# First layer norm of a tile made one step ahead of its projections, in a transformer block

## The edit

The pipeline gets a stage `ta` in front: in step n the first norm is made of tile n, and the projections (`t0`) are those of tile n-1, so everything from t0 on is one step later in number. GpSimd's power and VectorE's statistics, variance and n1 now belong to `ta`. VectorE's statistics and variance keep their places in the step; n1 moves from before the reciprocal of the cumulative sum to behind the product qT. Eight steps, not six, are unrolled at the start of each batch, and the loops are one turn shorter each. The buffers are the same: n1 has one, which VectorE fills again once TensorE has transposed the tile before.

```diff
--- before.py
+++ after.py
@@ -107,7 +107,7 @@
     return Tile(step - back, pair + (off // 2 - pair.b), off % 2, batch)
 
 
-STAGES = 6
+STAGES = 7
 
 
 def over_tiles(eng, body, before={}):
@@ -118,7 +118,7 @@
             before[step]()
         body(*[fixed_tile(step - s) for s in range(STAGES)])
 
-    for step in range(0, 6):
+    for step in range(0, 8):
         fixed(step)
 
     def loop(first, end, batch):
@@ -128,10 +128,10 @@
                 step, pair = Count(eng, i, 2, r, regs), Count(eng, i, 1, 0, regs)
                 body(*[looped_tile(step, pair, s, batch) for s in range(STAGES)])
 
-    loop(3, TB // 2, 0)
-    for step in range(TB, TB + 6):
+    loop(4, TB // 2, 0)
+    for step in range(TB, TB + 8):
         fixed(step)
-    loop(TB // 2 + 3, NT // 2, 1)
+    loop(TB // 2 + 4, NT // 2, 1)
     for step in range(NT, NT + STAGES - 1):
         fixed(step)
 
@@ -401,7 +401,7 @@
             sp.wait_ge(s["const_done"], 1)
             sp.dma_start(slots[E * REGION:E * REGION + P, :], no_row[:, :]).then_inc(s["nobody_in"], 16)
 
-            def keep(t0, t1, t2, t3, t4, t5):
+            def keep(ta, t0, t1, t2, t3, t4, t5):
                 if t4:
                     ge(sp, s["h2T_d"], t4.n + 1)
                     sp.dma_start(h2T_dram[ds(t4.n, 1), :, :].rearrange("o p d -> p (o d)"),
@@ -422,7 +422,7 @@
                 sp.wait_ge(s["qT_d"], NT)
                 sp.wait_ge(s["att_mm"], NT)
                 load_group(1, 1)
-            over_tiles(sp, keep, {NT + 2: first_groups})
+            over_tiles(sp, keep, {NT + 3: first_groups})
             for g in range(2, EARLY):
                 load_group(g, g % 2)
 
@@ -515,9 +515,9 @@
             gp.affine_select(out=own_head[:, :, :], in_=own_head[:, :, :], compare_op=ALU.is_ge, fill=0.0, base=HD - 1,
                              pattern=[[HD, 8], [0, HD]], channel_multiplier=-1).then_inc(s["const_done"], 1)
 
-            def step(t0, t1, t2, t3, t4, t5):
-                if t0:
-                    ge_all(gp, (s["ln1_var_d"], t0.n + 1), (s["n1_d"], t0.n))
+            def step(ta, t0, t1, t2, t3, t4, t5):
+                if ta:
+                    ge_all(gp, (s["ln1_var_d"], ta.n + 1), (s["n1_d"], ta.n))
                     gp.tensor_tensor(ln1_rstd[:, :], ln1_var[:, :], minus_half[:, :], ALU.pow).then_inc(s["ln1_rstd_d"], 1)
                 if t3:
                     ge_all(gp, (s["ln2_var_d"], t3.n + 1), (s["n2_d"], t3.n))
@@ -756,7 +756,7 @@
                 pe.wait_ge(s["shared_in"], 48)
                 pe.wait_ge(s["row_d"], NT)
                 shared_up(0, 0, 1, 0)
-            over_tiles(pe, step, {NT + 4: first_up})
+            over_tiles(pe, step, {NT + 5: first_up})
             shared_up(0, 0, 1, 1)
 
             for g in range(1, EARLY):
@@ -993,14 +993,14 @@
 
             by_head = lambda a: a.rearrange("p (h c) -> p h c", h=HEADS)
 
-            def step(t0, t1, t2, t3, t4, t5):
-                if t0:
-                    dve.bn_stats(ln1_stats[:, :], x_of(t0.n)).then_inc(s["ln1_stats_d"], 1)
+            def step(ta, t0, t1, t2, t3, t4, t5):
+                if ta:
+                    dve.bn_stats(ln1_stats[:, :], x_of(ta.n)).then_inc(s["ln1_stats_d"], 1)
                 if t1:
                     ge(dve, s["q_exp_d"], t1.n + 1)
                     dve.tensor_reduce(q_sum[:, :], by_head(q_exp[:, :]), AX.X, ALU.add).then_inc(s["q_sum_d"], 1)
-                if t0:
-                    ge_all(dve, (s["ln1_stats_d"], t0.n + 1))
+                if ta:
+                    ge_all(dve, (s["ln1_stats_d"], ta.n + 1))
                     dve.bn_aggr(ln1_mv[:, :], ln1_stats[:, :]).then_inc(s["ln1_mv_d"], 1)
                 if t1:
 
@@ -1010,18 +1010,13 @@
                         so_far = 0.0 if t1.first else k_norm[:, 1 - t1.p, j, P - 1:P]
                         dve.tensor_tensor_scan(k_norm[:, t1.p, j, :], ones[:, :], kT[:, t1.p, j, :], so_far, ALU.mult, ALU.add)\
                             .then_inc(s["kn_d"], 1)
-                if t0:
-                    ge(dve, s["ln1_mv_d"], t0.n + 1)
-                    ge(dve, s["ln1_rstd_d"], t0.n)
+                if ta:
+                    ge(dve, s["ln1_mv_d"], ta.n + 1)
+                    ge(dve, s["ln1_rstd_d"], ta.n)
                     dve.tensor_scalar(ln1_var[:, :], ln1_mv[:, 1:2], EPS, None, ALU.add).then_inc(s["ln1_var_d"], 1)
                 if t1:
                     ge(dve, s["q_sum_d"], t1.n + 1)
                     dve.reciprocal(q_rec[:, :], q_sum[:, :]).then_inc(s["q_rec_d"], 1)
-                if t0:
-                    ge(dve, s["ln1_rstd_d"], t0.n + 1)
-                    ge(dve, s["nT_d"], t0.n)
-                    dve.tensor_scalar(n1[:, :], x_of(t0.n), ln1_mv[:, 0:1], ln1_rstd[:, :], ALU.subtract, ALU.mult)\
-                        .then_inc(s["n1_d"], 1)
                 if t1:
                     ge(dve, s["kn_d"], KD * t1.n + KD)
                     ge(dve, s["qT_d"], t1.n)
@@ -1092,6 +1087,11 @@
                     ge(dve, s["qm_d"], t1.n - 1)
                     dve.tensor_tensor(qT[:, t1.p, :, :], ps[:, A_BANK + 3, 0:D].rearrange("p (j t) -> p j t", j=KD), k_rec[:, :, :],
                                       ALU.mult).then_inc(s["qT_d"], 1)
+                if ta:
+                    ge(dve, s["ln1_rstd_d"], ta.n + 1)
+                    ge(dve, s["nT_d"], ta.n)
+                    dve.tensor_scalar(n1[:, :], x_of(ta.n), ln1_mv[:, 0:1], ln1_rstd[:, :], ALU.subtract, ALU.mult)\
+                        .then_inc(s["n1_d"], 1)
                 if t4:
                     ge(dve, s["idx_d"], t4.n + 1)
                     ge(dve, s["rest_mm"], t4.n - 1)
```

## What the kernel has to compute

```python
def reference(x, w, w_out, Wg, W1, W2, W3, Ws1, Ws2, Ws3, c, wmod):   # x: (2, 2048, 256)
    def attn(x, w, w_out):                       # 16 heads of 16
        q, k, v = split(x @ w.T, 3)              # each to (B, H, T, L)
        k_exp = exp(k * L**-0.5) + 1e-06
        k_norm = cumsum(k_exp, over tokens)
        qs = softmax(q * L**-0.5, axis=-1) / k_norm
        # carry += k_t v_t^T ; y_t = qs_t . carry, over tokens
        return y @ w_out
    def ffn(x, Wg, W1, W2, W3, Ws1, Ws2, Ws3):   # 32 experts, top 4, capacity 4*P/E
        scores = softmax(x @ Wg); weights, indices = top_k(scores, 4)
        # per expert: gather its tokens, swiglu, times weight, scatter-add
        return y + swiglu(x, Ws1, Ws2, Ws3)
    sa, ca, ga, sb, cb, gb = modulation rows of silu(c) @ wmod
    h = layernorm(x) * (1 + ca) + sa
    x = x + ga * attn(h, w, w_out)
    h = layernorm(x) * (1 + cb) + sb
    return x + gb * ffn(h, ...)
```

## The kernel as it stood

| | us |
|---|---|
| median of 3 runs | 780.78 (780.52 to 782.4) |
| profiled execution, its own time | 783.19 |
| its span | 781.6 |
| TensorE busy | 691.1 (88%) |
| VectorE busy | 491.1 (63%) |
| ScalarE busy | 448.9 (57%) |
| GpSimd busy | 387.5 (50%) |
| from 120 to 180 us: TensorE, VectorE, ScalarE, GpSimd busy | 55.89, 46.68, 46.21, 29.41 of 60 |

### One profiled run, no edit

One profiled execution on the slowest core, in us unless ns is written; L12 is line 12 of the kernel. 1 busy time (PEld: TensorE's weight loads), 2 busy tenths in 40 slices (PEclk: granted clock), 3 DMA queues, 4 the chain that ended last, 5 costly groups with the idle time before them and its releaser, 6 DMA issues.

```text
span 781.6 us, 19900 instructions
## 1 busy us (share of the span) xinstructions
PE 691.1 (88%) x4772; PEld 518.4 (66%) x4773; DVE 491.1 (63%) x2297; ACT 448.9 (57%) x1140; POOL 387.5 (50%) x468
## 2 busy tenths in 40 slices
PE   5689999999899999998395999999999999979990
PEld 5357666666566666666244788888888788845550
DVE  2467777787577877775243565656565566528774
ACT  1258777877578777776221666666666666630100
POOL 2001455544555444444462566666566566547666
PEclk9589999999899999999597999999999999998996
DMA  9994221111121111113146555555555455439984
GB/s 293 308 303 155 72 72 70 64 58 67 59 73 65 59 63 63 70 70 125 71 155 183 157 158 152 154 157 156 160 157 160 145 159 158 131 110 324 318 290 143
DMA packets 73829, 111.54 MB, mean 143 GB/s; under 512 B 11447, under 2 KB 56380, under 8 KB 73793
## 3 DMA queue, kind: packets, MB, share of 16 engines
q1 hardware_dynamic: 57088, 72.15, 30.7%
q0 software_dynamic: 14592, 36.87, 13.0%
q10 hardware_dynamic: 2112, 2.10, 0.8%
HBM read 63.47 MB, written 51.78 MB: 147 GB/s over the span
## 4 chain that ended last, share of the span: by engine, by line
PE 42%; DMA 4%; issue 4%; SPq 2%; POOL 2%; DVE 1%; ACT 1%; POOLq 0%; DVEq 0%; ACTq 0%
PE ps L785 17%; PE ps L807 8%; PE ps L657 6%; PE ps L800 4%; PE ps L667 2%; PE ps L794 2%; DMA pair_rows<-work,dest 1%; DMA w<-pair_rows 1%; DMA slots<-row,slot_i 1%; SPq L364 1%; POOL slots L528 1%; POOL w L559 1%; DMA slots<-no_row 1%; SPq L356 0%; DMA work<-slots 0%
## 5 line engine op out<-in xcount | busy, mean ns | idle before, releaser
L551 POOL DMA_INDIRECT pair_rows<-work,dest x160 | 156.7, 979 | 122.5 <-issue 95.0
L785 PE MATMUL ps<-w,work 128*128 x640 | 166.3, 383 | 0.8 <-ACT work L929 0.3
L528 POOL DMA_INDIRECT slots<-row,slot_i x128 | 125.4, 979 | 61.9 <-issue 56.5
L785 PEld LDWEIGHTS ps<-w,work 128*128 128x128 f32 x640 | 122.0, 192 | 19.3 <-issue 2.9
L807 PE MATMUL ps<-w2e,work 128*128 x320 | 95.9, 382 | 0.9 <-DVE work L1227 0.7
L1227 DVE COPY work<-ps 128x128 f32<-128x128 f32 x160 | 46.9, 293 | 77.7 <-PE ps L794 76.0
L936 ACT ACTIVATE work<-ps,wt 128x256 f32<-128x256 f32 x160 | 75.7, 473 | 15.0 <-PE ps L807 2.7
L926 ACT ACTIVATE work<-ps 128x128 f32<-128x128 f32 x160 | 44.3, 277 | 64.1 <-PE ps L785 64.1
L524 POOL TENSOR_TENSOR ln_rstd<-ln_var,minus_half 128x1 f32<-128x1 f32 x32 | 17.6, 550 | 114.0 <-issue 75.2
L929 ACT COPY work<-ps 128x256 f32<-128x256 f32 x160 | 59.5, 372 | 25.0 <-PE ps L800 16.2
L832 ACT ACTIVATE work<-ps 128x1024 f32<-128x1024 f32 x64 | 65.4, 1023 | 12.7 <-PE ps L626 12.7
(11 more groups left out here) (178 smaller groups left out, 1420.3 us busy)
## 6 DMA issues: line engine op xcount, KB each, us to landing
work<-slots SPq DMA_DIRECT2D x160, 136.0 KB
w<-pair_rows SPq DMA_DIRECT2D x32, 512.0 KB, 4.7
w2e<-in_L_ffn_W_dram SPq DMA_DIRECT2D x1, 4096.0 KB, 23.8
h2T_dram<-work SPq DMA_DIRECT2D x32, 128.0 KB, 1.8
out_dram<-w SPq DMA_DIRECT2D x32, 128.0 KB, 3.7
x_all<-in_L_attn_x_dram SPq DMA_DIRECT2D x3, 1280.0 KB, 12.9
pair_rows<-work,dest POOLq DMA_INDIRECT x160
slots<-no_row SPq DMA_DIRECT2D x17, 136.0 KB, 3.1
```

The lines of the kernel that those rows point to most:

```text
L528: gp.indirect_dma_start(slots, bass.IndirectOffsetOnAxis(ap=slot_i[:, t5.p, k:k + 1], axis=0), row[:, t5.p, :], None).then_inc(scattered[t ...
L551: gp.indirect_dma_start(pair_rows, bass.IndirectOffsetOnAxis(ap=dest[:, q, :], axis=0), yb[:, q % 4, :], None, bounds_check=N * TOPK - 1, ...
L785: mm = pe.matmul(ps[:, 2 + q % 2, 0:2 * HE], xbT[:, q, j, :], w13[:, ds(e, 1), j, :].rearrange("p o n -> p (o n)"), start=(j == 0), stop=( ...
```

## Measured

Change in run time: -3.9%.

The changed kernel takes 750.56 us (median of 3 runs, 750.16 to 751.13) against 780.78: ratio 0.9608, 95% interval 0.9586 to 0.963. That is 30.2 us less, where 22.5 us (758 us, at best 753) were forecast. The profiled execution took 750.16 us, its span is 748.5 us.

The account below looks back on a forecast made before the run. The prediction took TensorE to set the tile stage's pace, idling mainly for the normed tile. Ordinary steps 14.5, change of batch 5 and start 3 us sum to 22.5 us saved, so 758 us, range 753 to 767.

Parts of the forecast that it names:

- TensorE sets the pace in the tile stage: Tile stage, about 20 to 360 us: TensorE busy about 56 of every 60 us, idling 20.1 us in waits for the normed tile.
- It takes power and n1 off this path: Steady step of 10.40 us: n1 is written a step before, so TensorE can transpose as soon as the logits are done.
- 0.05 to 0.1 us per step to hand back: Steady step: n1's 0.41 us lands late in VectorE's step; ScalarE, nearly without gaps, may return 0.05 to 0.1 us to TensorE.
- The term of 0.6 us per ordinary step: Ordinary steps of the tile stage: 0.6 us saved in each of some 24, together 14.5 us.
- The change of batch: Where GpSimd's gating weights delay the power: 3.4 us of idle plus 2.0 us of low clock, of which 5 us goes.
- The start: First tiles: tile 1's wait of 4.28 us becomes one for ScalarE's v copy, gaining 2 us; following tiles perhaps 1 us.
- The strongest case against, 785 us: All 32 steps: later n1 delays q_max, exponential and ScalarE's copies by 0.41 us, with as much lost elsewhere; slower, chance 0.03.

## Looking back

### Why the prediction had the direction and the cause of the wait, but not the size

**The main cause.** Before the change a steady step of 10.40 us was set by a loop of GpSimd and VectorE, and TensorE only waited for it. Both engines work in their written order: GpSimd's first power (of the first norm) stood behind four row scatters (4.85 us); VectorE waited for that power in front of n1 (1.48 us idle), and behind n1 stood the reciprocal, x1 (the sum of x and the output projection, which the second norm takes) and the variance of the second norm; for that variance GpSimd's second power waited, and with it the next four scatters. Start to start the step is 0.61 (first power to n1) + 0.33 (to the reciprocal) + 1.66 (to x1) + 1.74 (to the second power) + 1.21 (to the first scatter) + 4.85 (to the next first power) = 10.40 us, and nothing on this way waits for anything off it. The change opens the loop, because nothing early in VectorE's step waits for the power made in that step any more. The step then falls to what TensorE's own order takes, 9.51 us, and TensorE is busy 60.00 of 60 us. With 0.43 us more matmul work per tile the kernel before stayed the same (ratio 0.9987, 0.9969 to 1.0004) and the changed one took 764.72 us, 12 to 14 us more, its steady step 9.95 us in place of 9.51: before, TensorE did not set the pace; after, it does.

**"TensorE sets the pace in the tile stage": wrong, and the first step that failed.** It was read from TensorE's 56 busy us of 60 and from the waits, which name TensorE's wait for n1. Both are true and prove nothing about the pace: here TensorE was busy 93%, waited once per step, and was slack by that wait, since 0.43 us more matmul work per tile cost nothing. The Trainium skill ("Perfetto Trace Analysis", section Identifying the Most-Contended Engine) says to find the engine of highest occupancy and to optimize it first, but to judge TensorE by its weight loads and not by matmul busy time. From 120 to 180 us the weight loads were busy 40.12 us, VectorE 46.68; no engine was busy for all of these 60 us, TensorE's matmuls with 55.89 neither. The Trainium skill also says (the same title, section Optimization Strategy) to find what blocks a gap and to trace the data flow from there. These traces agree, if that is followed around the loop: from n1 back to the first power, to the scatters, to the second power, to x1, and to the n1 of the step before.

**"It takes power and n1 off this path": right.** With only the power made ahead, and n1 left in its own step and place, the kernel took 753.37 us with the same 9.51 us step. So the late power was the cause of the wait, as the prediction said; making the whole norm ahead adds little more, some 1.5 us at the start.

**Where n1 is put was taken for a small cost (0.05 to 0.1 us per step to hand back); that VectorE doesn't stand there for a power of the same step is the condition of the gain.** With the power and n1 both made a step ahead, but at its old place in VectorE's order, the kernel took 777.21 us: VectorE idled 2.08 us for the power, x1 came late, and TensorE's gap moved to the q projection (0.67 us). At the same place, but with a power made in the step before, n1 cost nothing (753.37 us, above). So the change gained by the new place of n1 what the forecast had not counted on. Data made a step ahead doesn't help as long as the in-order engine that makes it stands and waits with the loop's work behind it. At its new place n1 handed nothing back: no gap of TensorE was left. ScalarE, which the prediction had nearly without gaps, was busy 49.90 of 60 us.

**The term of 0.6 us per ordinary step was mis-sized; it measured 0.88,** 21.1 us in 24 steps instead of 14.5 (24 times 0.6 is 14.4). The prediction took the 0.70 us idle that the row shows and took 0.1 off. The right sum is loop less TensorE's own step, 10.40 - 9.51 = 0.89. The idle shown is short of that since a wait costs TensorE more than the row says: with a short artificial wait put into the changed kernel the rows show 0.37 us idle while the step grows by 0.53 us. The added 0.16 us is seen in the starts, too: from the start of the logits matmul to that of the transposes it was 1.20 us before and is 0.37 after, 0.83 less for 0.67 of idle. The Trainium skill ("TensorE: Matmul & The Clock Gate", Step-by-step: what each phase is for) says that one matmul's drain overlaps the fill of the next when they follow each other directly; the trace agrees, in that the logits matmul's row lasts 0.53 us in both kernels, but without a wait the transposes start 0.37 us behind its start, 0.16 us before that row ends.

**The change of batch: 5 us forecast, 6.4 measured over two steps,** 1.8 of which are the gain of two ordinary steps; the part that belongs to the place is 4.6. The mechanism was right (GpSimd's gating products delayed the power, and the clock fell behind the wait): with the four gating products (2.76 us on GpSimd) moved to the start, in the kernel before, this place took 4.9 us less. The changed kernel still makes them there, ahead of a power that is no longer needed in the same step, and its transposes there come 9.47 to 9.56 us apart.

**The start: 3 us forecast, 5.0 measured at tile 5.** Tile 1 does wait for ScalarE's copy of v, as predicted, and its idle fell from 4.28 to 2.16 us; what was too small was the gain of the tiles behind it: tile 2's projections started 2.98 us earlier than before, tile 3's and tile 4's 4.96 and 4.97 us. For tile 2 the matmuls of k and v took 2.89 us before and 1.98 after: before, TensorE idled 1.34 us for n1 just ahead of them and its granted clock fell again, to 0.61 and 0.54 from 46 to 50 us; after, that wait is gone and the clock stayed at 1.00 from 38 us on. The prediction had counted the clock at the change of batch and not here.

**The strongest case against, 785 us, didn't occur.** It had the later n1 delay q_max and what hangs on it. q_off did come later against ScalarE (its exponential waits 0.47 us, not 0.22), but TensorE had no wait from it, and the unrolled steps behind the change of batch took 9.5 us, as the looped ones did.

### To carry to other kernels

When engines run fixed orders and wait for each other, find what sets a step by following one start to the same start a step later, through every in-order queue. The terms always add up to the step; it is the loop only if no link of it waits for anything off the way. The gain of a change is then the loop less the next longest one (here TensorE's own work), not the idle time of the engine that waits. The cheapest check is to give the suspected engine a little more work: 0.43 us per step cost nothing before and all of it after. When something is made a step ahead, put the wait for its input behind everything that the loop needs.

### What the runs showed of the hardware that was not expected

- A wait of TensorE costs more than the idle in its row: 0.53 us of step for 0.37 us shown.
- The granted clock fell to 0.50, the lower level of 1.2 GHz, after TensorE had idled 3.37 us at the change of batch, and stayed at 1.00 through the same place when the idle was 2.94 us (two of the mask matmuls of each tile made twice). The transposes of tile 17 came 13.00 us behind those of tile 16 in both; the next came 12.41 us later with the fall and 10.30 without it, so the fall cost 2.1 us.
- VectorE's n1 took 0.62 to 0.65 us in 14 of 32 tiles of the changed kernel, each time when it started about 0.5 us behind the step's first indirect scatter on GpSimd (0.64 at 244.58 us, while a scatter of 244.09 to 245.13 was under way). In the other tiles it took 0.40 to 0.43 us, some of them beside a scatter too (0.40 at 206.62 us, a scatter of 206.16 to 207.20). What makes the difference is not known.
